# The last block of an adjacency product: steps 24 to 40 in chunks of four instead of two

### What is the reference?

```python
# x: 8192 x 64, adj: 8192 x 8192 of 0.0 and 1.0, W: 128 x 64, b: 64, all float32
deg = jnp.clip(jnp.sum(adj, axis=1, keepdims=True) + 1.0, 1.0, None)
h_neigh = (adj @ X + X) / deg
z = jnp.concatenate([X, h_neigh], axis=1) @ W + b
out = jax.nn.relu(z)
out = out / jnp.maximum(jnp.linalg.norm(out, axis=1, keepdims=True), 1e-12)
x = _layernorm(x + out, axis=-1)
```

### Which lines change?

The list of chunk sizes of the last group has two-step chunks for steps 8 to 24 only; steps 24 to 40 come in chunks of four, as steps 40 to 60 did before. The last group then has 21 chunks instead of 25. The host lays `adj` out by the same list. The degrees of the second group are multiplied after chunk 8 (step 22) instead of chunk 10 (step 26).

```diff
 GROUPS = (4, 3, 1)
-STEPS = ((4,) * 16, (4,) * 16, (4, 4) + (2,) * 16 + (4,) * 5 + (2, 2))
+STEPS = ((4,) * 16, (4,) * 16, (4, 4) + (2,) * 8 + (4,) * 9 + (2, 2))
 LAST = len(GROUPS) - 1
...
 NEIGHBOURS_AT = (None, 2, 1)
-DEGREES_AT = (None, 2, 10)
+DEGREES_AT = (None, 2, 8)
```

### Where does the old version spend its time?

One profiled execution on the slowest core, in us unless ns is written; L12 is line 12 of the kernel. 1 busy time (PEld: TensorE's weight loads), 2 busy tenths in 40 slices (PEclk: granted clock), 3 DMA queues, 4 the chain that ended last, 5 costly groups with the idle time before them and its releaser, 6 DMA issues.

```text
span 122.1 us, 1908 instructions; the slowest of 8 cores (118.4 to 122.1 us)
## 1 busy us (share of the span) xinstructions
PE 86.4 (71%) x676; PEld 46.1 (38%) x676; DVE 75.5 (62%) x116; ACT 19.2 (16%) x44; POOL 1.0 (1%) x9
## 2 busy tenths in 40 slices
PE   0000089699999999979979999868555757972930
PEld 0000022357355353436434566323222215962930
DVE  2000044699686868676869779699996867455053
ACT  0000500031223111113111130000024001002311
POOL 3000000000000000000000000000000000000000
PEclk9999999999999999999999999999999999998699
DMA  3969999999999999999999999999999999997200
GB/s 80 265 227 280 319 351 335 343 333 341 330 351 311 354 359 335 322 349 351 327 325 341 336 342 337 349 336 324 370 318 326 343 283 301 263 293 264 84 11 11
DMA packets 8793, 36.10 MB, mean 296 GB/s; under 512 B 1104, under 2 KB 3664, under 8 KB 6608
## 3 DMA queue, kind: packets, MB, share of 16 engines
q1 hardware_dynamic: 8640, 35.92, 89.5%
q10 hardware_dynamic: 144, 0.07, 0.4%
HBM read 35.72 MB, written 0.26 MB: 295 GB/s over the span
## 4 chain that ended last, share of the span: by engine, by line
DMA 65%; PE 26%; issue 4%; DVE 2%; SPq 1%; DVEq 0%
DMA ring<-adj 65%; PE hT_ps L504 11%; PE last_ps L514 8%; PE z_self_ps L547 2%; PE zn_ps L582 2%; PE deg_ps L594 1%; PE hT_ps L556 1%; SPq L225 1%; PE last_ps L532 0%; PE hT_ps L563 0%; PE zn_ps L563 0%; SPq L214 0%; DVE z L438 0%; DVE out_sb L478 0%; DVE square L444 0%
## 5 line engine op out<-in xcount | busy, mean ns | idle before, releaser
L504 PE MATMUL hT_ps<-ring,x_sb 128*64 128x512 f32 (+1 forms) x256 | 56.6, 565 | 27.7 <-DMA ring<-adj 27.6
L327 DVE TENSOR_TENSOR sums<-sums,ring 128x2048 f32<-128x2048 f32 (+1 forms) x28 | 56.6, 2023 | 18.2 <-DMA ring<-adj 18.0
L504 PEld LDWEIGHTS hT_ps<-ring,x_sb 128*64 128x64 f32 x256 | 17.8, 139 | 53.6 <-issue 49.8
L323 DVE TENSOR_TENSOR sums<-ring 128x1024 f32<-128x1024 f32 (+1 forms) x4 | 4.3, 1088 | 15.6 <-DMA ring<-adj 15.6
L514 PE MATMUL last_ps<-xw,last_sb 128*64 128x65 f32 x256 | 9.7, 242 | 3.1 <-issue 3.1
L514 PEld LDWEIGHTS last_ps<-xw,last_sb 128*64 128x64 f32 x256 | 9.3, 157 | 3.6 <-issue 3.3
L547 PEld LDWEIGHTS z_self_ps<-w_neigh_pair,x_pairs 128*128 128x128 f32 x64 | 7.8, 191 | 4.7 <-issue 4.7
L547 PE MATMUL z_self_ps<-w_neigh_pair,x_pairs 128*128 128x128 f32 x64 | 9.1, 285 | 0.0
L272 ACT ACTIVATE xw<-z_self_ps 128x512 f32<-128x512 f32 x8 | 4.8, 600 | 19.9 <-PE z_self_ps L547 19.9
L269 ACT ACTIVATE x_pairs<-last_ps 128x512 f32<-128x512 f32 x8 | 4.8, 598 | 11.3 <-PE last_ps L532 11.3
L532 PEld LDWEIGHTS last_ps<-identity,x_sb 128*128 128x128 f32 x32 | 3.4, 141 | 6.3 <-issue 6.3
(11 more groups left out here) (63 smaller groups left out, 33.3 us busy)
## 6 DMA issues: line engine op xcount, KB each, us to landing
ring<-adj SPq DMA_DIRECT2D x16, 1024.0 KB, 32.4
ring<-adj SPq DMA_DIRECT2D x16, 768.0 KB, 28.4
last_sb<-adj SPq DMA_DIRECT2D x18, 128.0 KB, 7.2
x_sb<-x SPq DMA_DIRECT2D x1, 2048.0 KB, 11.5
last_sb<-adj SPq DMA_DIRECT2D x7, 256.0 KB, 8.1
out<-out_sb SPq DMA_DIRECT2D x1, 224.0 KB, 2.0
params_sb<-params ACTq DMA_DIRECT2D x1, 64.0 KB, 11.7
out<-out_sb SPq DMA_DIRECT2D x1, 32.0 KB, 1.5
```

Source lines behind the costliest of these rows:

```text
L323: nc.vector.tensor_tensor(to, src[:, 0:half], src[:, half:c.width], ALU.add).then_inc(chunk_summed, 1)
L327: nc.vector.tensor_tensor(part[:, :], part[:, :], src, ALU.add).then_inc(chunk_summed, 1)
L504: last = nc.tensor.matmul(hT_ps[g][half * D:(half + 1) * D, 0:c.cols], x_sb[:, j, :], ring[:, c.slot, s * c.cols:(s + 1) * c.cols], start= ...
```

### What were the times without the change?

| | before |
|---|---|
| time, median of 3 runs | 124.66 us (123.89 to 126.39) |
| the profiled execution's own time | 123.72 us |
| its spans on the 8 cores | 118.4 to 122.1 us |
| DMA moved, core 5 | 36.10 MB, mean 296 GB/s |
| TensorE busy, core 5 | 86.4 us (71%) |
| VectorE busy, core 5 | 75.5 us (62%) |
| last_sb transfers of 128 KB, issue to landing | 7.2 us |

### Did it help?

The kernel now needs 0.63% more time.

The kernel after the change takes 124.48 us (median of 22 runs, 123.32 to 127.46); the kernel before, timed beside it, 124.19 us (22 runs). The ratio is 1.0063, with a 95% interval of 1.0034 to 1.0091: a small loss, within 2%, and clear of the noise in this comparison. Comparisons leave disturbed runs out; over all 22 runs of each the medians are only 0.29 us apart and both means are 124.6 us, so the loss shows in the undisturbed runs alone.

What follows compares the result with a forecast made beforehand. Transfers were taken to bound the kernel: the last landing 0.3 to 0.6 us sooner, less up to 0.25 us for the grain, degrees free, about 0.5 us off 124.66. Forecast 124.1 us, between 122.7 and 125.6.

Steps and rivals of the forecast that it cites:

- The transfers bound the end: Last group's steps: DMA engines, occupied 99 to 102%, set the pace; a sooner last landing lies wholly on the path.
- Half as many transfers in longer rows, so the last landing comes 0.3 to 0.6 us sooner: Steps 24 to 40: eight transfers become four; 1.05 MB in 2 KB rows take between 3.3 and 3.9 us.
- From the landing to the time: Kernel's ending: it waits for the last steps, so the sooner landing counts in full; about 0.5 us off 124.66.
- The packet size as the cause: Chunks of steps 24 to 40: rows of 2 KB instead of 1 KB bring the last landing 0.3 to 0.6 us sooner.
- The grain costs up to 0.25 us in the middle, nothing at the end: TensorE starts four steps only when all are there: up to 0.25 us at the middle wait, nothing at the last.
- The degrees earlier cost nothing: Second group's degree matmuls, two chunks earlier: 0.5 us of TensorE time that was idle later anyway.
- The way to the other side: longer idling on more cores, half the clock: Remaining steps after TensorE's idling: 5.0 instead of 2.4 us, slowest core about 126 us; slower by over 2%: 0.06.

### Why was the prediction wrong?

The main cause, as far as the runs show it, is when the transfers are issued. The kernel took 1.0063 of the time before. The change halves the number of issues for steps 24 to 40, and SyncE makes them in 2.8 us instead of 4.9 us. With the whole change kept and only three issues of the last group held back by 1.7 to 2.7 us, the kernel took 0.9974 (0.9945 to 1.0002) of the time before. How the earlier issues cost time is only argued: the leading DMA engines finish 0.3 to 0.5 us sooner and, as it seems, at the cost of the last ones, which TensorE waits for.

All landing times below are those of the last chunk, counted from the engines' mean landing of the last chunk of the first two groups, each the mean of 8 cores in one profiled execution.

- **The transfers bound the end.** The prediction said so, and put all of a sooner landing on the path. That held on the cores with the usual end, where TensorE finished 0.6 to 0.7 us after the last landing, before and after. It didn't hold on the slowest core of either profiled execution, and the slowest core is the metric: core 5 before finished 2.5 us after its last landing and core 6 after 2.8 us, because TensorE had stopped for 3.13 and 2.85 us and then ran at half clock.
- **Half as many transfers in longer rows, so the last landing comes 0.3 to 0.6 us sooner.** This is the step that failed. The last engine brought the last chunk at 15.54 us after the change; before, it did at 15.32 us in one execution and at 14.83 us in another. Two things were wrong in the step. It took the rate of the 16 DMA engines together for the landing of a chunk, but a chunk has landed when the slowest of them has finished. And it read the fall of the DMA rate under rows of 1 KB, from 314 to 270 GB/s, from one core; the mean of the eight cores fell from 316 to 291 GB/s in that trace and from 300 to 293 in a second one of the same kernel, by which the same 1.05 MB would gain 0.3 us at most. The longer rows did help where they are: from step 24 to step 40 the mean landing advanced by 3.2 us, against 3.5 to 3.7 with the old chunks of two steps and 3.8 with the four new chunks laid out in rows of 1 KB. But for the last chunk the mean of the engines came at 13.51 us, against 13.80 in the first profile and 13.49 to 13.52 in three later ones with the old chunks. The first engine ended at 12.21 us instead of 12.5 to 12.7, the last at 15.54 us instead of 14.8 to 15.3.
- **From the landing to the time.** The last landing moved by 0.2 us against one profile of the kernel before and 0.7 us against the other; the timed loss is 0.0063 of 124.19 us, 0.8 us. That landings account for it isn't shown: one execution's last landing has a standard error of 0.3 us, part of the engines' distance in the profile after was there before any engine had come to a merged transfer (3.7 us at the last chunk of the first two groups, 3.0 to 3.4 elsewhere), and the slowest core ended on TensorE's stop.
- **The packet size as the cause.** With the four new chunks laid out in rows of 1 KB and everything else as changed, the kernel took 1.0052 (1.0012 to 1.0092). The prediction had put the gain on the rows; the loss doesn't come from them.
- **The grain costs up to 0.25 us in the middle, nothing at the end.** With the old transfers and TensorE waiting for four steps at a time, the ratio was 1.0002 (0.996 to 1.0045), and the change with three issues held back has the new grain and no loss. A cost of the grain isn't seen.
- **The degrees earlier cost nothing.** Nothing speaks against it: moved alone, 0.9962 (0.9914 to 1.001). The six matmuls take 0.76 us, where the prediction had 0.5.
- **The way to the other side: longer idling on more cores, half the clock.** The time did go up, but not this way. A stretch of 3.4 us at a granted clock of 0.50 begins in the last block on four cores before and on three after. The worst cores are alike (core 5 before: 3.13 us of idling, then 5.01 us for 29 steps; core 6 after: 2.85 us, then 5.20 us), and on core 1 after the change the clock stayed at 1.00 behind a stop of 3.00 us.

Two things are open. Why some engines lag, and whether the leaders take bandwidth from them, isn't settled; that the mean stays near 13.5 us while the ends move apart fits a shared limit. And TensorE's stops vary much from one execution to the next, so that a part of the small loss may lie in them; no run held them fixed.

### What carries over to other kernels?

A transfer over 16 DMA engines lands with the slowest of them: before merging transfers, look at the times of a chunk's sixteen increments, not only at GB/s. In this stream a longer queue bought nothing in the mean, and the engines finished further apart; a short wait in the issuing engine, tied to the landing of an earlier chunk, took the loss away (0.9974 against 1.0063, each against the kernel before on its own chip).

Read a rate from all cores before it becomes a term of a sum: the profiled core's 270 GB/s were 291 on the mean of the eight. And look on the slowest core at how long after the last landing TensorE finishes, 0.6 us or 2.5, before a sooner landing is counted as time saved.

An experiment that cuts a transfer by partitions changes more than the number of issues (1.0169 here).

### What did the runs show of the hardware?

Transfers of 64 partitions with rows of 2 KB moved 219 to 231 GB/s on a core whose DMA engines counted as fully occupied, where the transfers of 128 partitions that followed on the same core gave 323 GB/s; the kernel took 1.0169 of the time before. The reason wasn't looked for.

TensorE stops on five of eight cores before and on seven after near the same instruction, after the 140th or 141st of the 256 records of the last block, for 0.2 to 3.1 us with no semaphore that it waits for; core 6 before stopped for 2.8 us after the 136th. A block of instructions of 16 KB lands shortly before it goes on: in the eight traces of eight cores each there are 26 stops after the 140th or 141st record, TensorE goes on 0.9 to 1.6 us after the block's packet has ended, and in none of the 64 does it begin the next record sooner than 0.9 us after that. So the times say that it waits for the block; no run changed it. The Trainium skill, "Runtime: NRT & Kernel Launch", section "Instruction fetch mechanics", says that instructions are fetched in blocks of 16 KiB by DMA while the engine runs and that this is mostly hidden. The trace agrees with the blocks (five instruction packets of 0.08 MB in all); hidden it wasn't on core 5 before, where the stop took 3.13 us, the granted clock fell to 0.50 after it, and the core became the slowest.
